# An expert stage with eight weight buffers, later rows turned before the other expert's second layer, and the stored rows added in mid-step

**Trace summary.** How to read it: one execution, slowest core, us unless ns; L and a number is a source line. 1 busy time by engine, 2 the same in 40 slices (tenths; PEclk the granted TensorE clock), 3 DMA queues, 4 the chain that set the end, 5 groups by cost and what they waited for, 6 DMA issues and landing times.

```text
span 1349.1 us, 36188 instructions
## 1 busy us (share of the span) xinstructions
PE 1130.0 (84%) x11313; PEld 920.8 (68%) x11314; DVE 926.6 (69%) x2776; ACT 818.0 (61%) x1675; POOL 810.0 (60%) x1041
## 2 busy tenths in 40 slices
PE   1999999998799999999999998447998889899600
PEld 0688888886577788787787877326777777777500
DVE  3888988986569999999999998603233333233287
ACT  1777777776578888788888786212443434344365
POOL 6888877753325777777777776744353344443433
PEclk9999999999999999999999999668999999999855
DMA  8789888860111222211112111115455565546399
GB/s 252 250 268 283 264 254 262 260 213 1 71 49 69 83 76 82 72 63 63 63 70 85 58 58 57 56 45 173 160 163 184 178 205 159 178 139 209 123 364 328
DMA packets 126168, 202.04 MB, mean 150 GB/s; under 512 B 18717, under 2 KB 89920, under 8 KB 123952
## 3 DMA queue, kind: packets, MB, share of 16 engines
q1 hardware_dynamic: 101776, 151.27, 33.1%
q0 software_dynamic: 24224, 48.72, 11.9%
HBM read 100.11 MB, written 96.01 MB: 145 GB/s over the span
## 4 chain that ended last, share of the span: by engine, by line
PE 71%; issue 7%; ACT 6%; DMA 6%; DVE 4%; POOL 2%; SPq 2%; DVEq 0%; ACTq 0%; POOLq 0%
PE c_ph L1246 6%; PE b_s L681 5%; PE b_s L696 5%; PE b_v L718 5%; ACT b_et L852 4%; PE a_bank L273 4%; PE c_pyl L1255 4%; PE a_bank L248 4%; PE a_bank L281 4%; DMA d_got<-back 3%; PE c_ph L1272 3%; PE c_py L1283 3%; PE c_py L1255 2%; PE b_x L779 2%; PE a_bank L254 2%
## 5 line engine op out<-in xcount | busy, mean ns | idle before, releaser
L646 POOL DMA_INDIRECT slots<-b_rows,b_sidx x256 | 260.7, 1018 | 95.1 <-issue 94.5
L1317 ACT ACTIVATE c_ht<-c_ph,b 128x128 f32<-128x128 f32 x256 | 73.0, 368 | 195.0 <-PE c_ph L1272 195.0
L1397 POOL DMA_INDIRECT back<-c_yl,c_dl x97 | 94.9, 979 | 154.1 <-DVE c_yl L1351 129.8
L977 DVE TENSOR_REDUCE b_mxp<-b_s 128x16 f32<-128x2048 f32 x64 | 146.8, 2293 | 32.1 <-PE b_s L681 31.9
L217 POOL DMA_INDIRECT a_emb<-in_table,ids x128 | 143.2, 1119 | 40.9 <-issue 40.6
L852 ACT ACTIVATE b_et<-b_s 128x2048 f32<-128x2048 f32 x64 | 120.2, 1877 | 30.6 <-PE b_s L696 28.7
L1309 ACT ACTIVATE c_htl<-c_ph,b 128x384 f32<-128x384 f32 (+3 forms) x132 | 73.5, 574 | 57.0 <-PE c_ph L1246 54.6
L1397 POOL DMA_INDIRECT back<-c_y,c_d x64 | 62.2, 971 | 68.0 <-DVE c_y L1367 51.0
L1246 PE MATMUL c_ph<-c_xtl,w 128*128 128x384 f32 (+3 forms) x264 | 89.7, 491 | 13.8 <-DVE c_xtl L1342 13.8
L1272 PE MATMUL c_ph<-c_xt,w 128*128 128x128 f32 x512 | 73.3, 288 | 20.0 <-issue 14.6
L681 PE MATMUL b_s<-b_kp,b_q 32*128 32x256 f32 x1024 | 73.4, 400 | 10.0 <-ACT b_et L852 10.0
(11 more groups left out here) (170 smaller groups left out, 3048.9 us busy)
## 6 DMA issues: line engine op xcount, KB each, us to landing
w<-in_w SPq DMA_DIRECT2D x64, 576.0 KB, 4.4
slots<-a_zrow SPq DMA_DIRECT2D x64, 528.0 KB
back<-b_zeros SPq DMA_DIRECT2D x16, 1024.0 KB, 4.5
d_got<-back SPq DMA_DIRECT2D x32, 512.0 KB, 5.6
attended<-b_xa SPq DMA_DIRECT2D x32, 256.0 KB
c_xs<-attended SPq DMA_DIRECT2D x64, 128.0 KB
out<-d_res POOLq DMA_DIRECT2D x32, 256.0 KB, 5.3
a_prev<-a_emb SPq DMA_DIRECT2D x32, 224.0 KB
```

What stands on the lines that cost most here:

```text
L646: nc_g.indirect_dma_start(ins["slots"], bass.IndirectOffsetOnAxis(ap=sidx[:, 2 * (z * G + t) + kk:2 * (z * G + t) + kk + 1], axis=0), rows ...
L977: V.tensor_reduce(mxp[:, 16:16 + 4 * P].rearrange("p (k r z) -> p r k z", k=4, z=32)[:, :, :, 0], p_s[:].rearrange("p (r k j) -> p r k j", ...
L1397: nc.gpsimd.indirect_dma_start(ins["back"], bass.IndirectOffsetOnAxis(ap=index, axis=0), rows, None, bounds_check=2 * TOKENS - 1, oob_is_e ...
```

**Timings so far.**

| | before |
|---|---|
| time, median of 3 runs (lowest, highest) | 1353.7 us (1348.16, 1354.9) |
| the profiled execution: time / span | 1350.84 us / 1349.1 us |
| granted TensorE clock, mean over the span | 0.946 |
| TensorE matmul busy | 1130.0 us, 84% of the span |
| VectorE / ScalarE / GpSimd busy | 926.6 / 818.0 / 810.0 us |
| share of the chain that ended last: TensorE / issue / DMA | 71% / 7% / 6% |
| weight loads of experts: count, size, issue to landing | 64, 576.0 KB, 4.4 us (median) |
| first and last first-layer matmul of the expert stage | 897.2 and 1267.2 us |

**Task.**

```python
# x2: 16384 tokens x 128; E = 64 experts, F = 512, C = 1024 places for each expert
probs = jax.nn.softmax(x2 @ wr, axis=-1)
gate_v, gate_i = jax.lax.top_k(probs, TOP_K)
...
buf = jnp.zeros((E, C, H), x2.dtype).at[ef, posc].add(tok)
h = jax.nn.gelu(jnp.einsum('ech,ehf->ecf', buf, w1) + b1[:, None, :])
y = jnp.einsum('ecf,efh->ech', h, w2) + b2[:, None, :]
ys = y[ef, posc] * (gf * keep)[:, None]
moe_out = ys.reshape(T, TOP_K, H).sum(axis=1).reshape(B, S, H)
return x + moe_out
```

**Patch.** The weights get four more buffers, which lie where the front stage had its own (that stage's buffers are now given back at its end, and the first four weight buffers are laid on the right side). SyncE loads the weights of expert e+4 in step e, behind the stored rows. TensorE transposes the later rows of expert i-1 before the second layer of expert i-2; without later rows the order is as before. VectorE copies the later rows before it evicts y0, and adds the stored rows right after y0. The loops have eight steps in a turn instead of four, and SyncE's last eight steps are written out. Elsewhere some semaphores are merged into one (`edges` and `zero_made` into `cleared`, `sided` and `mxp_made` into `prepared`, `zeros_made` into `made`), with the counts waited for adapted. `settle` increments a semaphore that nobody waits for.

```diff
-    s.w_loaded = [ctx.enter_context(nc.semaphore(f"w_loaded{i}")) for i in range(4)]
+    s.w_loaded = [ctx.enter_context(nc.semaphore(f"w_loaded{i}")) for i in range(8)]
...
 def front(nc, s, ins, held):
-    place = held
+    own_place = ExitStack()
+    place = own_place
 
     def sb(name, shape, dt=F32):
...
-    s.b1 = held.enter_context(nc.sbuf_tensor("b1", [P, E * FC], F32))
-    s.warm = held.enter_context(nc.sbuf_tensor("warm", [P, 1], F32))
-    s.w12 = [held.enter_context(nc.sbuf_tensor(f"w12_{i}", [P, 2 * FF + P], F32)) for i in range(4)]
+    s.b1 = held.enter_context(nc.sbuf_tensor("b1", [P, E * FC], F32, side="right"))
+    s.warm = held.enter_context(nc.sbuf_tensor("warm", [P, 1], F32, side="right"))
+    s.w12 = [held.enter_context(nc.sbuf_tensor(f"w12_{i}", [P, 2 * FF + P], F32, side="right")) for i in range(4)]
...
     own_bank.close()
+    own_place.close()
     return stage
...
-    RING = 4
+    RING, WRING = 4, 8
+    AHEAD = WRING - RING
     FIRST, TWO, FEW, MORE = 1, 2, 3, 4
     LATER = FEW + MORE
...
-        w12 = s.w12
+        w12 = s.w12 + [sb(f"w12_{i}", [P, 2 * FF + P]) for i in range(RING, WRING)]
...
-        def experts(body, eng, lag, lag_later):
+        def experts(body, eng, lag, lag_later, last=0):
 
 
             regs = [eng.alloc_register(f"rows{r}") for r in range(RING)]
 
-            def step(i, quad, ph, on):
+            def step(i, octet, ph, on):
                 if on(lag_later):
-                    eng.load(regs[ph], s.number[0:1, bass.ds(i - lag_later, 1)])
-                body(i, quad, ph, on, regs[ph])
-            for i in range(RING):
-                step(i, i // RING, i % RING, lambda l, i=i: 0 <= i - l)
-            with eng.Fori(1, E // RING) as quad:
-                for ph in range(RING):
-                    step(quad * RING + ph, quad, ph, lambda l: True)
-            for i in range(E, E + lag):
-                step(i, i // RING, i % RING, lambda l, i=i: i - l < E)
+                    eng.load(regs[ph % RING], s.number[0:1, bass.ds(i - lag_later, 1)])
+                body(i, octet, ph, on, regs[ph % RING])
+            for i in range(WRING):
+                step(i, i // WRING, i % WRING, lambda l, i=i: 0 <= i - l)
+            with eng.Fori(1, (E - last) // WRING) as octet:
+                for ph in range(WRING):
+                    step(octet * WRING + ph, octet, ph, lambda l: True)
+            for i in range(E - last, E + lag):
+                step(i, i // WRING, i % WRING, lambda l, i=i: i - l < E)
...
-                body(i, i // RING, i % RING, lambda l, i=i: 0 <= i - l < E, regs[i % RING])
+                body(i, i // WRING, i % WRING, lambda l, i=i: 0 <= i - l < E, regs[i % RING])
-        def by_count(eng, count, work):
+        def by_count(eng, count, work, none=None):
...
+            if none:
+                with eng.Else():
+                    none()
 
         def sync(sp):
-            def body(e, quad, ph, on, count):
+            def body(e, octet, ph, on, count):
+                ring, pair = ph % RING, ph % 2
                 after(sp, d0_done, e - RING + 1)
-                sp.dma_start(x0[ph][:], ins["slots"][bass.ds(e * CAP, P)]).then_inc(x0_loaded[ph], 16)
-
-                after(sp, y0_done, e - RING + 1)
-                if not isinstance(e, int):
-                    sp.dma_start(w12[ph][:],
-                                 ins["w12"][bass.ds(e, 1)].rearrange("a p f -> p (a f)")).then_inc(s.w_loaded[ph], 16)
+                sp.dma_start(x0[ring][:], ins["slots"][bass.ds(e * CAP, P)]).then_inc(x0_loaded[ring], 16)
 
                 def load(units):
                     for first, n in units:
-                        sp.dma_start(xl[ph][:, first:first + n, :],
+                        sp.dma_start(xl[ring][:, first:first + n, :],
                                      ins["slots"][bass.ds(e * CAP + (FIRST + first) * P, n * P)].rearrange(
-                                         "(p t) n -> p t n", t=n)).then_inc(xl_loaded[ph], 16)
+                                         "(p t) n -> p t n", t=n)).then_inc(xl_loaded[ring], 16)
+                after(sp, y0_done, e - RING + 1)
+                settle(sp, s)
                 by_count(sp, count, load)
                 after(sp, joined, e - 1)
-                sp.dma_start(xs[ph % 2][:], ins["attended"][:, bass.ds(e * PART, PART), :]).then_inc(xs_loaded[ph % 2], 16)
+                sp.dma_start(xs[pair][:], ins["attended"][:, bass.ds(e * PART, PART), :]).then_inc(xs_loaded[pair], 16)
+
+                if not isinstance(e, int) or e + AHEAD < E:
+                    ahead = (ph + AHEAD) % WRING
+                    sp.dma_start(w12[ahead][:],
+                                 ins["w12"][bass.ds(e + AHEAD, 1)].rearrange("a p f -> p (a f)")).then_inc(s.w_loaded[ahead], 16)
...
-            experts(body, sp, 0, 0)
+            experts(body, sp, 0, 0, last=WRING)
...
-                e1, b1_, q1 = i - 1, (ph - 1) % RING, quad + (ph - 1) // RING
+            def body(i, octet, ph, on, count):
+                ring, quad = ph % RING, octet * 2 + ph // RING
+                e1, b1_ = i - 1, (ph - 1) % RING
                 e2, b2_ = i - 2, (ph - 2) % RING
+                w1, o1, w2 = (ph - 1) % WRING, octet + (ph - 1) // WRING, (ph - 2) % WRING
+
+                def second():
+                    pe.wait_ge(ht0_done, FC * e2 + FC)
+                    after(pe, y0_done, e2)
+                    for ch in range(FC):
+                        last = nc.tensor.matmul(p_y[:, 0:P], ht0[b2_ % 2][:, ch, :],
+                                                w12[w2][:, FF + ch * P:FF + (ch + 1) * P],
+                                                start=(ch == 0), stop=(ch == FC - 1))
+                    last.then_inc(y0_ps, 1)
 
                 def later(units):
                     pe.reg_add(loads[b1_], loads[b1_], 16 * len(units))
...
                                                        s.ident[:])
                         last.then_inc(xl_ps, 1)
 
+                    if on(2):
+                        second()
                     pe.wait_ge(ht0_done, FC * e1 + FC)
                     for j, (first, n) in enumerate(units):
                         pe.reg_add(until, units_done, j + 1)
...
                             if j == 1:
                                 pe.reg_add(until, chunks_done, ch + 1)
                                 pe.wait_ge(htl_done, until)
-                            nc.tensor.matmul(p_h[ch][:, 0:n * P], w12[b1_][:, ch * P:(ch + 1) * P],
+                            nc.tensor.matmul(p_h[ch][:, 0:n * P], w12[w1][:, ch * P:(ch + 1) * P],
                                              xtl[:, first * P:(first + n) * P], start=True, stop=True).then_inc(hl_ps, 1)
 
                     after(pe, y0_done, e2 + 1)
...
                             for ch in range(FC):
                                 last = nc.tensor.matmul(yb[j][:, t * P:(t + 1) * P],
                                                         htl[:, ch, (first + t) * P:(first + t + 1) * P],
-                                                        w12[b1_][:, FF + ch * P:FF + (ch + 1) * P],
+                                                        w12[w1][:, FF + ch * P:FF + (ch + 1) * P],
                                                         start=(ch == 0), stop=(ch == FC - 1))
                         last.then_inc(yl_ps, 1)
                     if len(units) > 1:
...
 
                 if on(1):
                     pe.wait_ge(xt0_done, e1 + 1)
-                    pe.wait_ge(s.w_loaded[b1_], 16 * q1 + 16)
+                    pe.wait_ge(s.w_loaded[w1], 16 * o1 + 16)
                     after(pe, ht0_done, FC * (e1 - 1))
                     for ch in range(FC):
-                        last = nc.tensor.matmul(p_h[b1_ % 2][:, ch * P:(ch + 1) * P], w12[b1_][:, ch * P:(ch + 1) * P],
+                        last = nc.tensor.matmul(p_h[b1_ % 2][:, ch * P:(ch + 1) * P], w12[w1][:, ch * P:(ch + 1) * P],
                                                 xt0[:], start=True, stop=True)
                     last.then_inc(h0_ps, 1)
                 if on(0):
-                    pe.wait_ge(x0_loaded[ph], 16 * quad + 16)
+                    pe.wait_ge(x0_loaded[ring], 16 * quad + 16)
                     after(pe, xt0_done, i)
-                    nc.tensor.transpose(p_x[:, 0:P], x0[ph][:, 0:P], s.ident[:]).then_inc(x0_ps, 1)
-                if on(2):
-                    pe.wait_ge(ht0_done, FC * e2 + FC)
-                    after(pe, y0_done, e2)
-                    for ch in range(FC):
-                        last = nc.tensor.matmul(p_y[:, 0:P], ht0[b2_ % 2][:, ch, :],
-                                                w12[b2_][:, FF + ch * P:FF + (ch + 1) * P],
-                                                start=(ch == 0), stop=(ch == FC - 1))
-                    last.then_inc(y0_ps, 1)
+                    nc.tensor.transpose(p_x[:, 0:P], x0[ring][:, 0:P], s.ident[:]).then_inc(x0_ps, 1)
```

(82 more changed lines are left out.)

**Estimate beforehand.** The prediction took TensorE to set the pace in the expert stage, busy 103.5 of 120 us. Its terms, 11 + 5 + 1 - 3 = 14 us off 1353.7, gave 1339.5 us, range 1328 to 1352.

**After the run.** Run time went up by 9.6%.

The changed kernel takes 1483.0 us (median of 4 runs, 1475.6 to 1487.4) where the kernel before takes 1354.2 us beside it: a ratio of 1.096, 95% interval 1.091 to 1.101. It is 129 us slower; the forecast was 14 us faster. The profiled execution took 1475.6 us with a span of 1474.0 us. The work is the same: 11313 matmuls in both, and VectorE, ScalarE and GpSimd are as busy as before (925.3, 819.8 and 811.7 us). All the time is lost in the expert stage. From its first to its last first-layer matmul of the first rows it goes from 895.9 to 1390.1 us, where it went from 897.2 to 1267.2 us.

A forecast was written before the change was run, and what follows sets the result against it.

The forecast's parts named there:

- the third term: Expert loops, eight steps in a turn: half as many loop edges, a gain of about 1 us.
- The first term: Expert stage: later rows' transposes ahead of the other expert's second layer hide VectorE's copy; 13 less about 2, 11 us gained.
- The second term: Expert stage: stored rows added in mid-step free SyncE, weights come four experts sooner; 5 us gained of 14.
- The last term: First steps of the expert stage: loads of experts 4 to 7 stand ahead of the next x0, about 3 us lost.
- The strongest way to the other side: Runs of small experts: x0 behind a weight load lands 1 us late in some 25 steps, giving about 1365 us.

The follow-up runs named there:

- the shortened whole change: The whole change with ScalarE's loop of four steps and three of four partial products of the later rows' second layer left out: 1384.3 us, ratio 1.023.

**Why the prediction was wrong.**

The change gives the expert loop eight steps in a turn, turns later rows ahead of the other expert's second layer, adds stored rows in mid-step, and loads weights four experts ahead into eight buffers. I forecast a gain of 14 us, 1339.5 us; it took 1483.0 us against 1354.2 us.

**Main cause: TensorE's loop no longer stays on the chip.** With the kernel before and nothing changed but TensorE's loop from four to eight steps in a turn, the time was 1449.7 us against 1353.4 us: 96 us lost, where the whole change lost 129 us. TensorE's instruction queue (q8) read 159 packets of 16.4 KB instead of 83, and ahead of the first layer TensorE waited 69.6 us, where it had waited 14.6 us, for nothing that the profile shows ("issue"). When that same eight-step loop was cut from 2516 to 1556 instructions by leaving out some partial products, its time was 1302.7 us, against 1304.0 us for the four-step loop cut in the same way. So it is the code's length and not the turn that costs. The change's loop has 2957 instructions, more than twice the 1259 of before, since the second layer now also stands four times in each step, once in each arm of the branch on the count. It was read on and on, three or more packets in every 30 us from 910 to 1390 us, where the kernel before read none between 940 and 1240 us. This bears on what the Trainium skill states in "Runtime: NRT & Kernel Launch", section "Instruction fetch mechanics": it gives TensorE an instruction memory of 128 KiB, 2048 instructions, refilled in blocks of 16 KiB, and says that a taken branch whose target isn't in the current window of two such blocks has to wait for a DMA. The packets of 16.4 KB agree, and so do 2516 and 2957 instructions, which were read again throughout the stage. Loops of 1259 and 1556 instructions, though longer than two blocks, caused no reads in the middle of the stage, where the section speaks of purely sequential prefetch and no gain as from a cache; the measurement decides that. And 1997 instructions, just under the page's figure, were read again too, with 142 packets against 79 and 1384.3 against 1304.0 us.

**The failed step** is the third term, "half as many loop edges: about 1 us". It counted the jumps back and left out the length of the code between them. The longer turn by itself cost 96 us; and with it, the eight buffers and the longer loops of the other engines, the change took 141 us more than the same change with four buffers and four-step loops (1483.0 against 1341.7 us). The gain of 1 us isn't shown either: with short code, eight steps in a turn took 1302.7 us and four took 1304.0 us, within the noise. The page before already listed 83 instruction packets for the whole program, which I didn't look at; nothing in it said how long a loop may be.

**How a stall costs more than itself.** Of the 125 us that the expert stage grew in the profiled executions, 78 us are more idle time of TensorE and 47 us are the same 2206 matmuls at a mean granted clock of 0.85 instead of 0.98. After one stall of 4.31 us eight matmuls took 2.07 us at the 1.2 GHz level, where eight alike took 1.06 us at 2.4 GHz. My forecast had no term for the clock. The idle time that no data wait explains grew by more than 78 us, from 18.0 to 112.1 us, as other waits shrank. Of the 112.1 us, 30.0 us stand in the profile as waits for ScalarE's gelu, but in all 24 of them the gelu that was needed had ended before TensorE went idle.

**The first term came out near.** I took 11 us for the later rows' copies that are hidden behind the other expert's second layer. The change with four buffers and four-step loops took 1341.7 us against 1353.4 us, 11.7 us less, and TensorE's wait for those copies fell from 12.8 to 1.3 us. The new wait that I took 2 us off for, that of a large expert's second transposes for the next first block's copy, came to 2.0 us. That run also has the addition in mid-step, so the 11.7 us are for both.

**The second term, 5 us for weights sooner and a freer SyncE, is not shown.** One reason for it was wrong. With the addition in mid-step SyncE waited 186.1 us for y0's eviction where it had waited 193.3 us for the addition, so it was held about as long. What the eight buffers alone give stays open: each kernel with them that ran also read its loop again.

**The last term, 3 us lost in the first steps** because the loads of experts 4 to 7 stand ahead of the next x0, was near: in the changed kernel TensorE waited 2.1 us for x0 in the second step, where the kernel before waited for none there. Added up exactly, the terms give 1339.7 us and not 1339.5.

**The strongest way to the other side was the wrong one.** I named x0's loads coming late behind the weights. In the changed kernel TensorE waited for x0 27.6 us, of which 25.5 us are at the start of the stage, so 2.1 us otherwise; before, it was 30.5 us with 25.3 us at the start. (25 us lost and 11 us regained would also give 1368 us, not the 1365 us that I wrote.)

**What is left.** The time with TensorE's loop alone lengthened (1449.7 us) less the gain of the new order (11.7 us) would be 1438 us; the change takes 45 us more. In the profiled executions the same sum leaves 36 us; there TensorE has 23 us more idle time without a data wait than with its loop alone lengthened (112.1 against 88.9 us), and its matmuls take 9 us longer (371.9 against 362.4 us). ScalarE's longer loop is no part of that: with it back at four steps the change took 1482.4 us, though q14, the instruction queue that serves ScalarE, read 40 packets less. The likely rest is more of the same: 15 more q8 packets (174 against 159), and the second layer, now behind the jump, with 45.0 us of issue waits ahead of it where it had 0.7 us. With the same new order and a loop of four steps (1479 instructions) it had 7.8 us, so it isn't the place behind the jump alone. This was argued from the traces and not isolated. The share of the eight buffers, and that of the longer loops of VectorE, GpSimd and SyncE, if any, was not separated from it.

**What to carry to other kernels.**

Before a loop's turn is made longer, or its body is copied into the arms of a branch, count the instructions of the loop on each engine and look at the instruction queues' packets: packets that keep coming throughout the loop's time mean that it is read again and again. Here TensorE kept a loop of 1556 instructions and not one of 1997; where between them the limit lies was not measured. If deeper buffers ask for a longer turn, first see whether the gain from the order of work alone can be had in the short loop, as it could here, with 1341.7 us.

**What the runs showed of the hardware.**

- Extra reads of TensorE's code went with 96.3 us / 76 packets = 1.3 us for each in the kernel with its loop alone lengthened, and 80.4 / 63 = 1.3 us in the shortened whole change (which also has the gain of the new order). These are quotients of this kernel, where TensorE sets the pace, and a few of the packets are code that is only longer and read once (the shortened kernel read 85 with eight steps and 79 with four, at the same time). In the change it is 141.3 us / 90 = 1.6 us for each against the same change with four-step loops.
- DMA was busy only 42% of the stage in the changed kernel, against 52% before, and q8 moved 1.5 MB more in all. So the bytes of the reads weren't the limit; that their delay was is argued from the stalls of 2 to 5 us.
- ScalarE's loop of 553 instructions went with 40 more packets than one of 277, and the time was the same (1483.0 and 1482.4 us). ScalarE had time to spare: it waited 319.5 us of the changed kernel's stage for TensorE's first layer.
- The wait that a profile names can be the wrong one: 30.0 us stood as TensorE's wait for ScalarE's gelu, and in all 24 cases the gelu that was needed had ended before.
